# Pairing the last two query blocks of tier 2 into one task a head pair, with new filler rates

## The diff under test

Blocks 2 and 3 of a head pair in tier 2 follow each other and share one load of K, V and Q, as blocks 0 and 1 do; there are 18 tasks in place of 24. The last unit of block 2 is now the last but one of all. `rate1` goes from 3.1 to 3.7 and `rate2` from 2.45 to 1.7. In the loop behind the last step, 16 atoms are put in a turn in place of 8, the turn's clock goes on by 3 in place of 1, and the layer norm's `app` operations are emitted as they fall due, with what is left after the loop. The semaphore of the two stores of x1 is split into two.

```diff
-UNITS += [(s, hp) for hp in range(6, 12) for s in range(2)] + [(s, hp) for s in (2, 3) for hp in range(6, 12)]
+UNITS += [(s, hp) for s0 in (0, 2) for hp in range(6, 12) for s in (s0, s0 + 1)]
-NTASK = 24
+NTASK = 18
 def task_of(u):
-    return UNITS[u][1] if u < 36 else u - 24
+    return UNITS[u][1] if u < 24 else 6 + (u - 24) // 2
 def last_unit(a):
-    return 4 * a + 3 if a < 6 else (2 * a + 13 if a < 12 else a + 24)
+    return 4 * a + 3 if a < 6 else 2 * a + 13
-def schedule(rate1=3.1, rate2=2.45, bonus=7.0):
+def schedule(rate1=3.7, rate2=1.7, bonus=7.0):
...
-    late(True)
     mask(NSTEP - 2)
     mask(NSTEP - 1)
     values(NSTEP - 2)
     values(NSTEP - 1)
     while ("wo", 3, 7) not in done:
-        now[0] += 1
+        now[0] += 3
         row()
         norm()
+        late()
         output(True)
-        pump(8.0)
-        late(True)
+        pump(16.0)
     row(True)
     norm(True)
+    late(True)
     base.extend(("wo", 3, fm) for fm in range(8, 16))
...
             s, hp = UNITS[last_unit(a)]
-            nt, q0, nq = 8 * s + 8, 512 * s if s > 1 else 0, 512 if s > 1 else 1024
+            nt, q0, nq = 8 * s + 8, 512 * (s - 1), 1024
```

More of the change, by code:

```diff
@@ L383, in build_program @@
     d_w = [S("d_w%d" % i) for i in range(NW)]
-    d_x1s = S("d_x1s")
+    d_x1s = [S("d_x1s0"), S("d_x1s1")]
     d_x1 = [S("d_x1%d" % i) for i in range(4)]
@@ L421, in qslot @@
         a = task_of(u)
-        return A(st_o + (a % 2) * ST + 8256 + (512 * UNITS[u][0] if a < 12 else 0), 512, r0=64 * hd, rows=64)
+        return A(st_o + (a % 2) * ST + 8256 + (512 * UNITS[u][0] if a < 12 else 512 * (UNITS[u][0] - 2)), 512, r0=64 * hd, rows=64)
     def psv(slot):
@@ L810, in store_x1 @@
         sy.dma_start(out=x1spill.rearrange("p (f t) -> p f t", f=16)[:, :, (s - 2) * 512:(s - 1) * 512],
-                     in_=A(XR[s % 2], 8192).rearrange("p (f t) -> p f t", f=16)).then_inc(d_x1s, 16)
+                     in_=A(XR[s % 2], 8192).rearrange("p (f t) -> p f t", f=16)).then_inc(d_x1s[s - 2], 16)
     def sp_attention(sy):
@@ L1107, in dve_ffn @@
                     v.wait_ge(s_app, 64)
-                    v.wait_ge(d_x1s, 16)
+                    v.wait_ge(d_x1s[0], 16)
                 v.wait_ge(s_si, K + 1)
@@ L1114, in dve_ffn @@
                 if k == 48:
-                    v.wait_ge(s_ap2, 16) if blk == 1 else v.wait_ge(d_x1s, 32)
+                    v.wait_ge(s_ap2, 16) if blk == 1 else v.wait_ge(d_x1s[1], 16)
                 v.tensor_tensor(hslot(blk, k), banks(4 * (k % 2) + 2, 2), A(s_o + (k % 2) * 1024, 1024),
@@ L1172, in sp_ffn @@
         sy.dma_start(out=eye, in_=eyes).then_inc(d_eye, 16)
-        sy.wait_ge(d_x1s, 32)
+        sy.wait_ge(d_x1s[0], 16)
+        sy.wait_ge(d_x1s[1], 16)
         sy.wait_ge(s_pc, 192 - 3)
```

## The computation

```python
Q_all, K_all, V_all = x @ W_Q, x @ W_K, x @ W_V        # x: (4, 4096, 2048)
# tiers of 4, 8 and 12 heads of 64; tiers 0 and 1 get a low-rank addition to K and V
scores = einsum('bhqd,bhkd->bhqk', Qh, Kh) / sqrt(64)
attn = softmax(where(causal, scores, -1e30))
out = einsum('bhqk,bhkd->bhqd', attn, Vh)
x = layernorm(x + concatenate(head_outs) @ W_O)
h = silu(x @ w_gate) * (x @ w_up)                      # 2048 -> 8192
h_sparse = sparsify_2to4(h)                            # keep 2 of 4 by magnitude
x = layernorm(x + h_sparse @ w_down)
```

## Where the time went without the edit

| What | Value |
|---|---|
| Median of 3 runs | 4298.71 us (4297.72 to 4419.48) |
| The profiled execution's own time | 4341.34 us |
| Its span, slowest core (core 4) | 4339.6 us |
| Spans of the cores | 4284.0 to 4339.6 us |
| PE busy | 4221.1 us (97%) |
| DVE busy | 1147.5 us (26%) |
| ACT busy | 1035.0 us (24%) |
| Chain of waits | PE 92%, ACT 3%, DMA 2% |

### Its profile

One profiled execution on the slowest core, in us unless ns is written; L12 is line 12 of the kernel. 1 busy time (PEld: TensorE's weight loads), 2 busy tenths in 40 slices (PEclk: granted clock), 3 DMA queues, 4 the chain that ended last, 5 costly groups with the idle time before them and its releaser, 6 DMA issues.

```text
span 4339.6 us, 52029 instructions; the slowest of 8 cores (4284.0 to 4339.6 us)
## 1 busy us (share of the span) xinstructions
PE 4221.1 (97%) x20240; PEld 1847.2 (43%) x20240; DVE 1147.5 (26%) x1801; ACT 1035.0 (24%) x1058; POOL 226.8 (5%) x421
## 2 busy tenths in 40 slices
PE   8999999999799989999999999999999999999998
PEld 2334444444333334444444444444444444444443
DVE  3321222223235433222222210002442222220002
ACT  0005777776677840000000000000000000000000
POOL 0000000000000000000000000000000000000000
PEclk8889999999999999999999999999999999999999
DMA  8782423325523325444444444445554444444443
GB/s 145 139 165 62 88 63 82 71 62 127 128 89 106 89 67 95 77 78 75 76 78 77 75 78 73 73 75 120 112 107 78 76 75 78 77 74 76 75 73 107
DMA packets 138827, 384.02 MB, mean 88 GB/s; under 512 B 10736, under 2 KB 59568, under 8 KB 134624
## 3 DMA queue, kind: packets, MB, share of 16 engines
q0 software_dynamic: 70480, 257.19, 35.5%
q1 hardware_dynamic: 68112, 123.51, 8.9%
HBM read 578.94 MB, written 58.88 MB: 147 GB/s over the span
## 4 chain that ended last, share of the span: by engine, by line
PE 92%; ACT 3%; DMA 2%; issue 2%; DVE 1%; POOL 0%; ACTq 0%; SPq 0%; DVEq 0%; POOLq 0%
PE ps L963 41%; PE ps L986 20%; PE ps L626 7%; PE ps L651 5%; PE ps L612 4%; PE ps L647 4%; PE ps L660 3%; ACT ar L682 3%; PE ps L485 1%; PE ps L502 1%; PE ps L478 1%; DMA ar<-w1k 1%; PE ps L471 1%; DMA rspill<-ar 1%; PE ps L1000 1%
## 5 line engine op out<-in xcount | busy, mean ns | idle before, releaser
L963 PE MATMUL ps<-ar 128*128 128x512 bf16 x8192 | 1771.5, 379 | 5.1 <-DVE ar L1031 4.4
L963 PEld LDWEIGHTS ps<-ar 128*128 128x128 bf16 x8192 | 802.0, 98 | 974.4 <-issue 10.2
L986 PE MATMUL ps<-ar 128*128 128x512 bf16 x4096 | 888.9, 379 | 0.0
L682 ACT ACTIVATE ar<-ps 128x1024 bf16<-128x1024 f32 x816 | 786.4, 1022 | 328.5 <-PE ps L612 326.0
L1011 ACT ACTIVATE ar<-ps 128x1024 bf16<-128x1024 f32 x128 | 131.1, 1025 | 2064.8 <-PE ps L963 2064.7
L986 PEld LDWEIGHTS ps<-ar 128*128 128x128 bf16 x4096 | 400.8, 98 | 483.3
L1116 DVE TENSOR_TENSOR ar<-ps,ar 128x1024 bf16<-128x1024 f32 x128 | 156.7, 1224 | 1210.6 <-PE ps L963 1210.6
L626 PE MATMUL ps<-ar 128*65 128x512 bf16 (+3 forms) x1920 | 435.5, 354 | 28.8 <-DVE ar L756 15.7
L612 PE MATMUL ps<-ar 64*128 64x512 bf16 (+3 forms) x1920 | 265.8, 355 | 40.5 <-ACT ar L682 37.6
L626 PEld LDWEIGHTS ps<-ar 128*65 128x65 bf16 x1920 | 201.2, 113 | 206.8 <-issue 63.8
L651 PE MATMUL ps<-ar 128*128 128x512 bf16 x1152 | 286.1, 390 | 1.1 <-DVE ar L540 1.1
(11 more groups left out here) (103 smaller groups left out, 1650.7 us busy)
## 6 DMA issues: line engine op xcount, KB each, us to landing
ar<-wg POOLq DMA_DIRECT2D x128, 512.0 KB, 5.7
ar<-wu POOLq DMA_DIRECT2D x128, 512.0 KB, 5.8
ar<-wd POOLq DMA_DIRECT2D x128, 512.0 KB, 5.8
ar<-xb POOLq DMA_DIRECT2D x17, 2048.0 KB, 20.3
outT<-ar SPq DMA_DIRECT2D x32, 512.0 KB, 3.6
vspill<-ar SPq DMA_DIRECT2D x16, 780.0 KB, 17.0
ar<-vspill SPq DMA_DIRECT2D x12, 1040.0 KB, 10.7
kspill<-ar SPq DMA_DIRECT2D x16, 768.0 KB, 4.3
```

Source lines behind the costliest of these rows:

```text
L682: a.activation(eslot(n), banks(2 * (n % 2), 2), AF.Exp, scale=0.125).then_inc(s_exp, 1)
L963: mm = t.matmul(bank(b + 2 * w + th), wslot(p + w)[:, kc * 128:(kc + 1) * 128], x1f(blk, kc)[:, th * 512:(th + 1) * 512], start=(kc == 0), ...
L986: mm = t.matmul(bank(b + th), wslot(p)[:, kk * 128:(kk + 1) * 128], hslot(blk, k)[:, th * 512:(th + 1) * 512], start=(j == 0 and kk == 0), ...
```

## A guess before measuring

PE was taken to bound attention steps with filler, ScalarE those without. Short units 32 to 39 us, long units about 3, tail waits about 11 and 3, less perhaps 10, made about +40 us: 4338 us, range 4290 to 4385.

## On the chip

Change in run time: +1.5%.

The changed kernel is slower. The ratio to the kernel before is 1.0146, 95% interval 1.0117 to 1.0176, which on 4298.7 us is 63 us; it took 4364 and 4367 us. Many executions of either kernel ran with the cores of a die at a lower granted clock, so only the others are compared, and the profile before, in which four cores were at 0.978 to 0.985, is read by core 3, whose span was 4292.4 us. The profiled execution of the changed kernel has core spans of 4352.1 to 4362.6 us at clocks of 0.987 to 0.988.

A forecast was written before the change was run, and what follows sets the result against it.

The forecast's parts named there:

- the hole: Short units, from projections' end near step 440 to first output work near 540: about 67 more bare steps, costing 32 to 39 us.
- the long units: After step 540: rate 1.7 ends blocks 0 and 1 near step 741, 17 more bare steps, about 3 us.
- the tail: Behind the last step: PE waits about 11 us for evictions behind some 12 `app` slices, some 3 us more at sums.
- PE bounds with filler, ScalarE without: Attention steps: PE bounds with filler; a bare step has 0.86 us of PE work against a 1.02 us exponential on ScalarE.
- What was to be given back: Whole attention part: six loads fewer and a shorter end return perhaps 10 us.
- The strongest way to the other side: Short units: bare steps cost little, early residual transfers miss the larger loads, the stall goes; 4280 us; over 2% faster: 0.02.

## Afterwards

### Why the prediction was right, and which term was too small

The main cause of the measured 63 us: all matmuls are still there, but two stocks of filler left the steps that needed them, and those steps did not become shorter by what the filler had cost. Some 320 matmuls of projections were drawn out of the short units (steps 442 to 539 have 511 matmul records in place of 828), and the 168 matmuls of block 2's output work were moved behind the last step. On top of it the new tail makes PE wait for VectorE. By stretches on one core: 27 us more up to step 540, 23 us less in steps 540 to 815, 63 us more behind the last exponential. A matmul of 512 columns costs 0.216 us (1770.1 us over 8192 such matmuls in the feed-forward part), so 36 us merely moved, and the 67 us are 27 up to step 540, 13 that the later steps did not give back, 17 for the order of VectorE's work in the tail, and 10 more in the tail.

**The direction and the whole.** Forecast was +40 us, 4338 us, range 4290 to 4385; a ratio of 1.0146 was measured, about 4362 us. The direction was right and the time lies in the range; the size was short by more than a third. Its terms were further off than their sum: the hole was put 5 to 12 us too high, the long units 10 us too low and the tail 13 us too low, and 10 us were to come back that did not. That they partly cancel is luck.

**PE bounds with filler, ScalarE without.** The first half held: in the 677 us from 295 us on, PE was busy 671.8 us. The second was too simple. With the exponential halved in 131 of the 200 bare steps the kernel got only 19 us faster where 35 were expected; steps 714 to 815 took 102 us in place of 115, with ScalarE down to 72 us of work. The mechanism "a bare step wastes PE time" is shown; that ScalarE alone is to blame for it is not.

**The hole in the short units.** The prediction put it at 32 to 39 us, from 67 more bare steps. The count was right (the built schedule has 66), the price too high. With the first rate at 3.7 alone in the old order the kernel took 1.0049 of the time before (1.0032 to 1.0067), 21 us; with the rate back at 3.1 in the changed kernel it took some 20 us less. The cause is shown from both sides. By the windows it is 27 us, of which the long wait for the row of reciprocals is no part, as both kernels have it (PE waits 12.0 us, before 13.3 us). From the granted clocks of those steps (0.84 against 0.93 before), some 7 us of it would be steps at 1.2 GHz, by estimate.

**The tail, the term that was mis-sized most.** The prediction put PE's wait at about 11 us, behind some 12 slices of `app` at 1.38 us, and 3 us at the sums: 14 us. The tail grew by 63 us, of which the moved matmuls are 36, so its waits cost 27. The long wait was 18.45 us: fourteen slices, each 1.59 us with the gaps between its two instructions, 22.3 us in all, against 4.5 us of matmuls that PE had left. With the slices spread out among the matmuls and nothing else changed, the tail took 90 us in place of 107 and the kernel 1.0109 in place of 1.0146. The other 10 us are there in the spread tail too, where PE's waits at evictions and sums are 7 us longer than before (11 us in place of 4). The clock was 0.92 over the tail, but most of its low stretch was the idle time itself: only seven matmuls behind it came at half speed. The Trainium skill, Perfetto Trace Analysis, section "Per-engine timelines", says that the execution queues of VectorE and ScalarE are strictly first in, first out; the trace agrees: the evictions started at 1597.83 us, 0.6 us after the last slice's last instruction had started, though PE had been idle for 17 us.

**The long units, mis-sized too.** The prediction allowed 17 more bare steps and about 3 us between step 540 and the last one, and counted block 2's matmuls as 200. By the built schedule 168 left this stretch, 36 us of PE work, and it became 23 us shorter: a loss of 13 us. The number of bare steps was near (88 became 102), though not where they lie: before, filler ran out at step 742 and not near 758, with a gap of 14 bare steps at 664 to 677, and after it runs out at step 714 and not near 741. What was wrong is the price. The last 73 steps before took 80 us, 1.10 us each, and the last 102 after took 115 us, against 0.86 us of their own matmuls, (435.5 + 265.8) / 816: a loss of 0.24 to 0.27 us a step in place of 1.02 - 0.86 = 0.16. So the bare steps at the end lose 27 us where they lost 17. The other 3 us lie in the steps with filler, which is thinner there (1.7 matmuls a step in place of 2.45); why was not tested. The Trainium skill, ScalarE: Activation LUTs, section "What ACT_TABLE_LOAD costs", gives 186 ns + 0.833 ns a column for an activation with immediate scale and bias. By that an estimate is 1039 ns for 1,024 columns and 613 ns for 512; the traces show 1022 and 594 ns. So the exponential itself was priced well, and what was missed lies around it.

**What was to be given back.** Six loads fewer and a shorter end were to return 10 us. No stretch shows it: among PE's waits from 1100 us to the end of the attention part in the kernel before, all are for ScalarE or VectorE and none for a load. With the old rates the paired kernel was still slower than the kernel before (1.0147, 1.0091 to 1.0203), by 54 us or more in each of its four runs: most of the loss needs no change of rate.

**The strongest way to the other side** was that the row stall would vanish and the time be 4280 us. It did not vanish; it moved with the end of the projections (its end from 1145 to 1068 us on core 3) and nearly kept its length.

With the rate put back and the slices spread out together, the kernel still took 1.0074 (1.0051 to 1.0097) of the time before. That rest is some 30 us. By windows, 8 us lie up to step 540, where the paired load ends the projections at step 499 in place of 507, and 24 us behind it, where block 2's last unit is now the last but one of all, so that its output work fills no steps. That no other place for that work would win it back was not tried.

### What to carry to other kernels

Filler is a stock to be spent where the steps need it. Count what filler is ready in each stretch before changing the order of units or a rate: a rate that finishes one stock early only helps if the next is ready by then, and work moved out of ScalarE-paired steps costs its full price at the new place and returns less at the old one (here 36 us of matmuls moved, 23 us returned). In a dense tail look at the in-order queue of the engine that evicts: side work emitted in one lump ahead of an eviction stalls PE by what the lump exceeds PE's matmuls in hand (22.3 us of it made PE wait 18.45 us here); one slice per eight matmuls won 17 us of that back.

### What the runs showed of the hardware

- Halving the columns of an exponential from 1,024 to 512 took it from 1022 to 594 ns, so by estimate some 166 ns of it do not scale (2 x 594 - 1022).
- An idle time of PE of 18.45 us went with a lower clock. When PE started again, the weight loads of its first seven matmuls came 0.43 us apart, and from 1601.59 us on 49 of them took 10.46 us, 0.21 us each:

```profile
1599.04 0.15 PEld L660 LDWEIGHTS ps<-ar 128*128 128x128 bf16 x1 [0.27 <-issue]
1599.46 0.15 PEld L660 LDWEIGHTS ps<-ar 128*128 128x128 bf16 x1 [0.27 <-issue]
...
1601.59 10.46 PEld L660 LDWEIGHTS ps<-ar 128*128 128x128 bf16 x49 [0.26 <-issue]
```

- The window of 30 us around that wait had PE busy 11.2 us at a granted clock of 0.74, read on another core of the same execution:

```profile
1580.00:1610.00 30.00, 11.20 (x51) 4.70 (x49) 24.43 (x37) 0.00 (x0) 0.00 (x0) 0.74 0.01 4
```

- A row of 2 KB is sent to memory and spread back over 64 partitions. With two loads of 2 MB in the other queue and the DMA engines at a share of 0.9 or more, 27 us passed on core 3 of the changed kernel from the issue of its store (1038.98 us) to the norm behind it (1066.36 us), 20 of them before the load back was issued. In the kernel before, at a share of 0.27, it was 8.7 us (1058.21 to 1066.89 us on core 3).
